# Attention with a raw buffer for each weight, batch 0 kept in SBUF, and the output additions and the low part of ctx on other engines

**Profiler page.** One profiled execution on the slowest core, in us unless ns is written; L12 is line 12 of the kernel. 1 busy time (PEld: TensorE's weight loads), 2 busy tenths in 40 slices (PEclk: granted clock), 3 DMA queues, 4 the chain that ended last, 5 costly groups with the idle time before them and its releaser, 6 DMA issues. The chain is left out here.

```text
span 2801.1 us, 48035 instructions
## 1 busy us (share of the span) xinstructions
PE 2467.6 (88%) x14872; PEld 1934.6 (69%) x14872; DVE 2061.3 (74%) x3444; ACT 1262.8 (45%) x2315; POOL 1412.3 (50%) x1225
## 2 busy tenths in 40 slices
PE   3658998889888988898889879999983999999997
PEld 1336666666666666666666658878773999999997
DVE  3348877888778878887878763666656888888885
ACT  2324444444444444444444433333322666666664
POOL 0034555455545554545455534434332777777774
PEclk7879999999999999999999989999996999999999
DMA  8686666677666667766766622001014999999996
GB/s 249 251 221 171 158 174 169 171 161 171 170 170 160 170 168 172 176 155 167 171 177 169 158 69 106 16 31 45 0 46 167 266 269 268 267 265 269 268 269 123
DMA packets 189337, 477.74 MB, mean 171 GB/s; under 512 B 46800, under 2 KB 66640, under 8 KB 180048
## 3 DMA queue, kind: packets, MB, share of 16 engines
q1 hardware_dynamic: 118496, 385.44, 50.5%
q0 software_dynamic: 28672, 67.13, 10.9%
q10 hardware_dynamic: 42096, 24.25, 3.0%
HBM read 396.63 MB, written 80.08 MB: 170 GB/s over the span
## 5 line engine op out<-in xcount | busy, mean ns | idle before, releaser
L556 POOL TENSOR_TENSOR qrot<-prod 128x512 f32<-128x512 f32 x128 | 162.3, 1291 | 505.9 <-DVE prod L906 505.9
L650 ACT ACTIVATE attn<-ps_s,nmax 128x512 f32<-128x512 f32 x256 | 175.2, 687 | 345.5 <-DVE nmax L922 345.5
L1652 POOL DMA_INDIRECT out<-y_e,rows x128 | 226.3, 1768 | 96.9 <-DMA out<-y_e,rows 43.2
L595 POOL TENSOR_TENSOR qcut<-qrot,qcut 128x512 fp32r<-128x512 f32 x192 | 255.5, 1360 | 0.0
L838 PE MATMUL ps_t<-attnT,kv 128*128 128x512 f32 x512 | 239.1, 610 | 0.7 <-ACT attnT L659 0.7
L952 DVE MAX8 top<-left 128x8 f32<-128x512 f32 x304 | 210.2, 691 | 19.8
L765 PE MATMUL ps_q<-xs,wq 128*128 128x512 f32 x768 | 189.2, 396 | 24.8 <-DMA xs<-via_xs 24.8
L954 DVE MATCH_REPLACE8 left<-top,left 128x512 f32<-128x512 f32 x288 | 194.8, 676 | 0.0
L765 PEld LDWEIGHTS ps_q<-xs,wq 128*128 128x128 f32 x768 | 147.2, 192 | 56.9 <-issue 24.3
L799 PE MATMUL ps_q<-qcut,w 128*128 128x512 f32 x576 | 174.8, 443 | 13.1 <-POOL qcut L595 11.7
L922 DVE TENSOR_REDUCE nmax<-ps_s 128x1 f32<-128x512 f32 x256 | 173.5, 686 | 14.5 <-PE ps_s L123 9.2
(11 more groups left out here) (240 smaller groups left out, 7441.6 us busy)
## 6 DMA issues: line engine op xcount, KB each, us to landing
xs<-via_xs SPq DMA_DIRECT2D x256, 512.0 KB, 6.3
idxr<-via_idxh SPq DMA_DIRECT2D x512, 132.0 KB, 5.3
raw_g<-in_w_gate SPq DMA_DIRECT2D x64, 512.0 KB, 6.1
raw_u<-in_w_up SPq DMA_DIRECT2D x64, 512.0 KB, 7.9
raw_d<-in_w_down SPq DMA_DIRECT2D x64, 512.0 KB, 5.7
idx<-in_idx SPq DMA_DIRECT2D x16, 528.0 KB, 7.9
via_xs<-xs SPq DMA_DIRECT2D x4, 2048.0 KB, 6.4
via_lutgu<-w_gu ACTq DMA_DIRECT2D x16, 352.0 KB, 3.1
```

Source lines behind the costliest of these rows:

```text
L556: pool.tensor_tensor(qrot[:, t, :], prod[:, 2 * t, :], prod[:, 2 * t + 1, :], ALU.add)\
L595: pool.tensor_tensor(qcut[:, 1, t, :], qrot[:, t, :], qcut[:, 0, t, :], ALU.subtract)\
L650: act.activation(attn[:, j, :], ps_s[j % 2][:, :], ACT.Exp, bias=nmax[:, b % 2, j:j + 1], accum_out=esum[:, b % 2, j:j + 1]).then_inc(s["e ...
L1652: pool.indirect_dma_start(a["acc"][:, :], bass.IndirectOffsetOnAxis(ap=rows[:, qq, n:n + 1], axis=0), y[:, qq % 2, n, :], None, compute_op ...
```

**Starting point.**

| | before |
|---|---|
| median of 3 runs | 2804.39 us (2799.49 to 2809.17) |
| profiled execution, its own time | 2802.86 us |
| its span in the trace | 2801.1 us |
| TensorE matmul (PE) busy | 2467.6 us, 88% of the span |
| TensorE weight load (PEld) busy | 1934.6 us, 69% |
| VectorE (DVE) busy | 2061.3 us, 74% |
| ScalarE (ACT) busy | 1262.8 us, 45% |
| GpSimd (POOL) busy | 1412.3 us, 50% |

**Computes.**

```python
def _L0_xattn_ref(hidden_q, kv_c, Wq, w_kc_q, w_kc_kv, W_qr, W_kr, Wo):
    q_hk = (hidden_q @ Wq.T).reshape(Bv, Sv, H, K)
    q_big = jnp.einsum('bshk,hkq->bshq', q_hk, w_kc_q)
    q_big = _apply_rope(q_big, sin_q[None, :, None, :], cos_q[None, :, None, :])
    kv_r = _apply_rope(kv_c, sin_k[None], cos_k[None])
    q_r = jnp.einsum('bshq,hqr->bhsr', q_big, W_qr)
    k_r = jnp.einsum('bld,hdr->bhlr', kv_r, W_kr)
    scores = jnp.einsum('bhsr,bhlr->bhsl', q_r, k_r)
    attn = jax.nn.softmax(scores, axis=-1)
    ctx_c = jnp.einsum('bhsl,bld->bhsd', attn, kv_r)
    ctx_lat = jnp.einsum('bhsd,hkd->bhsk', ctx_c, w_kc_kv)
    ctx = ctx_lat.transpose(0, 2, 1, 3).reshape(Bv, Sv, H * K)
    return ctx @ Wo.T
...
x = x + jnp.tanh(g_xattn[0]) * _L0_xattn_ref(_layernorm(x, axis=-1), ctx_512, ...)
x = x + jnp.tanh(g_ffn[0]) * _L0_ffn_ref(_layernorm(x, axis=-1), ...)
x = x + jnp.tanh(g_xattn[1]) * _L1_xattn_ref(ctx_512, _layernorm(x, axis=-1), ...)
x = x + jnp.tanh(g_ffn[1]) * _L1_ffn_ref(_layernorm(x, axis=-1), ...)
```

**Patch.** Each of wq, wc, w1 and w2 gets a raw buffer of its own, and the next head's are fetched early in the head before. The stage in front works through the batches in the order 1, 2, 3, 0, leaves batch 0's tokens in the buffer that attention reads, and prepares wq and wc of head 0; its tables lie in buffers of late heads, whose weights are therefore fetched later. Of the four output additions of a unit, two become a scaled copy by ScalarE into `prod` and an addition by GpSimd (`copy_out`, `put_out`). The second ScalarE copy of ctx goes, and VectorE makes the low part straight from PSUM (`ctx_low`). VectorE also makes the low part of w2, and its order within a unit is another.

```diff
-        xs = sb("xs1", [P, 2, 2, KT, SEQ], F32R)
+        ORDER = (1, 2, 3, 0)
+        other = sb("xs_other", [P, 2, KT, SEQ], F32R)
+        xs = (other, head0["xs"])
...
+            sp.dma_start(idx0, a["idx"][0]).then_inc(s_small, 16)
+            for b in ORDER:
...
+            sp.wait_ge(s_idx0h, 1)
+            sp.dma_start(head0["raw_q"], a["wq"][0]).then_inc(s_small, 16)
+            sp.dma_start(head0["raw_c"], a["wc"][0]).then_inc(s_small, 16)
...
+            for w, raw in (("wq", "raw_q"), ("wc", "raw_c")):
+                pool.tensor_tensor(head0[w][:, 1, :], head0[raw], head0[w][:, 0, :], ALU.subtract)
...
+                if n == 0:
+                    act.wait_ge(s_rope, 6)
+                    weights(BATCH - 1)
+                    act.wait_ge(s_small, 144)
+                    for w, raw in (("wq", "raw_q"), ("wc", "raw_c")):
+                        act.activation(head0[w][:, 0, :], head0[raw], ACT.Copy).then_inc(s_once, 1)
...
-        xs = sb("xs", [P, 2, KT, SEQ], F32R)
-        raw = {m: sb("raw_" + m, [P, DIM]) for m in "ab"}
-        wq = sb("wq", [P, 2, KT * HK], F32R)
-        wc = sb("wc", [P, 2, 4 * P], F32R)
+        xs, wq, wc = (head0[m] for m in ("xs", "wq", "wc"))
+        raw = {"q": head0["raw_q"], "c": head0["raw_c"], "1": sb("raw_1", [P, D_CQ]), "2": sb("raw_2", [P, DIM])}
...
-        out_bank = (ps_t[2], ps_t[0], ps_t[1], ps_q)
+        out_bank = (*ps_t, ps_q)
...
-        SHARES = ((0, 6), (6, 7), (7, 10)), ((10, 16), (16, 17), (17, 20)), \
-                 ((20, 26), (26, 27), (27, 30)), ((30, 36), (36, 37), (37, 2 * ROUNDS + 3))
+        SHARES = ((0, 3), (3, 5), (5, 7), (7, 10)), ((10, 13), (13, 15), (15, 17), (17, 20)), \
+                 ((20, 23), (23, 25), (25, 27), (27, 30)), ((30, 33), (33, 35), (35, 37), (37, 2 * ROUNDS + 3))
...
-            load(raw["b"][:, :], a["wq"], 0, "b_in")
-            tokens(0, 0)
-            load(raw["a"][:, :], a["wc"], 0, "a_in")
+            load(raw["1"][:, :], a["w1"], 0, "w_in")
             sp.dma_start(rot[:, :, :], a["rot"]).then_inc(s["rot_in"], 16)
             replicate(0, 0)
-            sp.wait_ge(s["b_lo"], 1)
-            load(raw["b"][:, 0:D_CQ], a["w1"], 0, "b_in")
+            tokens(1, 1)
+            load(raw["2"][:, :], a["w2"], 0, "w2_in")
             load(aff[:, :], a["aff"], 0, "aff_in")
             replicate(0, 1)
-            tokens(1, 1)
 
             def body(h):
                 more = not (isinstance(h, int) and h == HEADS - 1)
                 for b in range(BATCH):
                     u = h * 4 + b
-                    if b == 0:
-                        sp.wait_ge(s["a_lo"], h * 2 + 1)
+                    if b == 0 and more:
+                        need(sp, s["idx_cast"], h)
                         stand(sp)
-                        load(raw["a"][:, :], a["w2"], h, "a_in")
-                        if more:
-                            need(sp, s["idx_cast"], h)
-                            stand(sp)
-                            load(idx[:, :], a["idx"], h + 1, "idx_in")
-                    if b == 1 and more:
-                        sp.wait_ge(s["b_lo"], h * 2 + 2)
-                        stand(sp)
-                        load(raw["b"][:, :], a["wq"], h + 1, "b_in")
-                    if b == 2 and more:
-                        sp.wait_ge(s["a_lo"], h * 2 + 2)
-                        stand(sp)
-                        load(raw["a"][:, :], a["wc"], h + 1, "a_in")
+                        load(idx[:, :], a["idx"], h + 1, "idx_in")
                     if b < 2 or more:
                         replicate(h + (b + 2) // BATCH, (b + 2) % BATCH)
-                    if b == 3 and more:
-                        sp.wait_ge(s["b_lo"], h * 2 + 3)
+                        tokens(u + 2, (b + 2) % BATCH)
+                    if b == 0 and more:
+                        sp.wait_ge(s["w_lo"], h * 3 + 1)
                         stand(sp)
-                        load(raw["b"][:, 0:D_CQ], a["w1"], h + 1, "b_in")
-                    if b < 2 or more:
-                        tokens(u + 2, (b + 2) % BATCH)
+                        load(raw["q"][:, :], a["wq"], h + 1, "w_in")
+                        load(raw["c"][:, :], a["wc"], h + 1, "w_in")
+                        load(raw["1"][:, :], a["w1"], h + 1, "w_in")
+                    if b == 1 and more:
+                        sp.wait_ge(s["w2_lo"], h + 1)
+                        stand(sp)
+                        load(raw["2"][:, :], a["w2"], h + 1, "w2_in")
...
-            def ctx_low(u):
-                pool.wait_ge(s["ctx_evac"], u * 2 + 2)
-                pool.tensor_tensor(ctx[:, 1, :], ctx_raw[:, :], ctx[:, 0, :], ALU.subtract).then_inc(s["ctx_lo"], 1)
-
-            low_part(wq, "b", 1)
-            low_part(wc, "a", 1)
+            def put_out(u, b):
+
+                for j in range(2):
+                    pool.wait_ge(s["o_copy"], u * 2 + j + 1)
+                    need(pool, s["o_put"], u * 2 - 6)
+                    xt = x_sb[:, b * SEQ_T + j, :]
+                    pool.tensor_tensor(xt, prod[:, 4 + j, :], xt, ALU.add).then_inc(s["o_put"], 1)
...
                     for t in range(QT):
                         query_low(u, t)
+                    if b == 3 and more:
+                        low_part(wq, "q", h * 4 + 3)
+                        low_part(wc, "c", h * 4 + 4)
                     if not first:
-                        ctx_low(u - 1)
-                    if b == 3 and more:
-                        low_part(wq, "b", h * 2 + 3)
-                        low_part(wc, "a", h * 2 + 3)
-                        low_part(w1, "b", h * 2 + 4)
+                        put_out(u - 1, (b - 1) % 4)
                     if b == 1 and more:
                         cast_indices(h)
                     lut_add(h, b)
                     if not last:
                         ab_add(u + 1)
+                        if b == 3:
+                            low_part(w1, "1", h * 4 + 5)
                         c_add(u + 1)
 
             loop(pool, body)
-            ctx_low(UNITS - 1)
+            put_out(UNITS - 1, 3)
...
-                act.activation(ctx_raw[:, :], ps_t[1][:, :], ACT.Copy).then_inc(s["ctx_evac"], 1)
                 act.activation(ctx[:, 0, :], ps_t[1][:, :], ACT.Copy).then_inc(s["ctx_evac"], 1)
+
+            def copy_out(u, b):
+
+                act.wait_ge(s["recip"], u + 1)
+                for j in range(2):
+                    act.wait_ge(s["o_full"], u * 4 + j + 1)
+                    need(act, s["o_put"], u * 2)
+                    act.activation(prod[:, 4 + j, :], out_bank[j][:, :], ACT.Copy, scale=rsum[:, b % 2, j:j + 1])\
+                        .then_inc(s["o_copy"], 1)
...
-            high_part(wq, "b", 1, "q_full", 0)
-            high_part(wc, "a", 1, "cc_full", 0)
-            high_part(w1, "b", 2, "qp_full", 0)
             evac_q(0)
+            high_part(w1, "1", "w", 16, "qp_full", 0)
 
             def body(h):
                 for b in range(BATCH):
                     first = isinstance(h, int) and u == 0
                     last = isinstance(h, int) and u == UNITS - 1
                     more = not (isinstance(h, int) and h == HEADS - 1)
-                    if b == 1:
-                        high_part(w2, "a", h * 2 + 2, "o_full", h * 16)
-                    if b == 3 and more:
-                        high_part(wq, "b", h * 2 + 3, "q_full", h * 4 + 4)
-                        high_part(wc, "a", h * 2 + 3, "cc_full", h * 8 + 8)
                     query_high(u, 0)
                     if not first:
                         evac_back(u - 1)
                     query_high(u, 1)
                     evac_lut(u)
                     query_high(u, 2)
+                    if b == 1:
+                        high_part(w2, "2", "w2", h * 16 + 16, "o_full", h * 16)
+                    if b == 3 and more:
+                        high_part(wq, "q", "w", h * 48 + 64, "q_full", h * 4 + 4)
+                        high_part(wc, "c", "w", h * 48 + 64, "cc_full", h * 8 + 8)
                     if not first:
                         evac_ctx(u - 1)
                     evac_qp(u)
-                    if b == 3 and more:
-                        high_part(w1, "b", h * 2 + 4, "qp_full", h * 4 + 4)
+                    if not first:
+                        copy_out(u - 1, (b - 1) % 4)
                     exps(u, b, (0, 1))
                     if not last:
                         evac_q(u + 1)
                     exps(u, b, (2, 3))
                     if b == 1:
                         act.wait_ge(s["aff_in"], h * 16 + 16)
-                        need(act, s["kept_made"], h)
-                        act.activation(tanh[:, :], aff[:, :], ACT.Tanh, scale=0.5 * AFF_SCALE)\
+                        need(act, s["aff_out"], h * 16)
+                        act.activation(kept[:, :], aff[:, :], ACT.Tanh, scale=0.5 * AFF_SCALE)\
                             .then_inc(s["tanh_done"], 1)
```

(189 more changed lines are left out.)

1 line of the change is left out of this document (removed).

**Forecast.** TensorE was taken to set the attention stage's pace; 93 + 30 + 15 = 138 us saved gave 2666 us, 8 times in 10 between 2630 and 2715 us.

**Effect.** Faster: a run takes 2.7% less time than it did.

The kernel after the change takes 2728.47 us (median of 4 runs, 2722.07 to 2728.86) against 2803.27 us before: a ratio of 0.9726, with a 95% interval from 0.9703 to 0.9749. It is 75 us faster; 138 us had been forecast (2666 us against 2804 us).

What follows compares the result with a forecast made beforehand.

Steps and rivals of the forecast that it cites:

- the wait for w1: First term, boundary between heads: weights fetched three units ahead save 15 x (5.0 + 1.2) = 93 us of TensorE standing still.
- VectorE's new order delays the low part of qp: Inside the attention stage: the condition under which the gain would be less than 138 us; no size given.
- The wait for the low part of ctx: Second term, attention stage: one copy and one VectorE subtraction replace three operations; 30 us counted of TensorE's 38.9 us wait.
- the output additions moved to ScalarE and GpSimd: Attention stage: moving two off VectorE relieves the engine following TensorE most closely, but was given nothing extra.
- The start: Third term, start of attention: first tokens, wq and wc already on chip save 15 us; first w1 was waited for 10.8 us.
- The slower case: Each unit: copies before the exponentials, with GpSimd additions, delay it 3.8 us, 243 us in all, giving 2909 us; slower 0.04.
- TensorE is then nearly always busy: Attention stage after the change: the reason given why the gain would not exceed 138 us.

**Why the prediction missed: the jump back of VectorE's loop.**

**The main cause.** The attention stage works through 64 units, one for each head and batch, four to a head, and VectorE's program loops over the heads. With that loop in a better place the change gives 159 us; as it stands, a new wait takes 84 us of them back. After the change the loop begins and ends, by chance, at such a place in instruction memory that its first instructions are no longer there when VectorE jumps back; they are fetched again by DMA, with five packets of 8 KB of instructions in each head. At 13 boundaries of heads VectorE stood still for 7.6 us on average, the low part of ctx, which it now makes, came late, and TensorE waited 60.7 us for it; its matmuls right behind such a wait lasted 0.63 us instead of 0.40 us. With eight tiny instructions put in front of the loop the kernel took 2645.0 us instead of 2728.5 us, and the fetches were gone (in the traces 79 of the 86 us between the two lie between the ends of the first and the last unit; the rest was not followed); with 119 put in front of the loop of the kernel before, which had no such fetches, they appeared, and it took 2835.7 us instead of 2804.2 us. The loop that was fetched again has 275 records of VectorE in one pass, the one before the change, which was not, has 285: its place decides, and not its length alone.

"Runtime: NRT & Kernel Launch" of the Trainium skill (Instruction fetch mechanics) says that a taken branch whose target is outside the small window of instructions held forces a DMA fetch before execution goes on. The trace agrees: 6.2 us from branch to the next instruction, with one packet in between. The same section of the Trainium skill gives 16 KiB blocks for refills; VectorE's packets here are 8,192 bytes, and the measurement decides. By that section's 512 instructions in 32 KiB such a packet is an estimated 128 instructions, so the 275 of one pass reach into three packets or into four, depending on where the loop starts. The second stop of 2.5 us, right behind the first instruction, says that the loop began one instruction ahead of a boundary: by the estimate it reached into four packets (1 + 128 + 128 + 18), and eight instructions further on into three (121 + 128 + 26). How many packets VectorE holds at a time was not measured.

**The step that failed.** The prediction counted 6.2 us at each of 15 boundaries of heads, 93 us in all, for the wait for w1, and took it that with w1 fetched early nothing else would be waited for there. The wait for w1 did go: the unit that had it, the last of a head, fell from 27.6 to 20.7 us. But the unit behind it, the first of the next head, rose from 21.3 to 27.5 us, so the two together fell by 0.8 us. With the loop moved by eight instructions they take 42.1 us instead of 49.0 us. Less gain was forecast for the case that VectorE's new order delays the low part of qp. That was the right engine for the wrong reason: inside the loop TensorE waited 5.3 us in 1160 us for the low part of qp and 59.3 us for that of ctx, and with VectorE's first two steps of a unit put back in the old order the kernel took 2724.7 us, with gaps of 7.9 us.

**Point by point.**
- The wait for w1, forecast at 93 us: a buffer for w1 alone gave 65 us. Of the 6.2 us that were forecast for a boundary, the unit that had the wait gave 5.4 us, and the next two units took 1.2 us back; why they grew was not tried.
- The wait for the low part of ctx, forecast at 30 us, and nothing for the output additions moved to ScalarE and GpSimd: too small. With the loop moved by eight instructions a head takes 83.7 us against 88.5 us with the buffer for w1 alone, and 16 heads x 4.8 us is 76 us. With the buffer alone TensorE still waited 34 us for ctx in 1160 us, and 29 us for the low parts of queries and q and for the copied transposes; with the loop moved it waited 19 us in such a stretch, and not for ctx. Which of the moved additions, the shorter ctx path and the new order brings how much was not tried apart.
- The start, forecast at 15 us: the first query product began at 160.8 instead of 177.3 us, 16.5 us earlier, and the first unit ended 13 us earlier. This term was about right.
- The sum of 138 us was near the 159 us that the change gives with VectorE's loop in a better place (2645.0 against 2804.2 us), but in part by luck: the first term was too large and the second too small. The 84 us taken back were in none of its terms.
- The slower case, that two copies by ScalarE and two additions by GpSimd delay each unit by 3.8 us: no. Units without the gap are 20.6 to 21.0 us long against 21.1 to 22.7 before, and ScalarE's exponentials still wait 270 us in all for VectorE's maxima.
- "TensorE is then nearly always busy" holds once the gap is gone: 1134.8 of 1160 us, against 1081.7 us with it.

**What to carry to other kernels.**

When engines run loops, look after each change at the packets of the instruction queue on the profile's page and at waits marked "issue" on the first instruction of a loop: 32 packets became 97 here, and ending that was worth 84 us of 2728. Shifting a loop by a few cheap instructions in idle time tells in one run whether its place is the cause, and may be the mend. A removed wait is worth what the next one behind it leaves over, so a change should be judged by the length of whole periods (here heads, 92.7 to 89.8 to 83.7 us), not by the wait that went.

**What the runs showed of the hardware.**

- VectorE's jump back took 0.3 us from the branch to the loop's first instruction where that was still held, and 3.5 to 6.5 us where it was fetched, with a second stop of 2.0 to 3.4 us soon behind it, for the next packet. With the DMA engines 96% busy the first fetch took 6.2 us, with 52% 3.6 us; in both the instruction followed 1.8 us after its packet's start. The second stops in these two places, with the DMA engines 1 to 3% busy, were 2.5 and 2.0 us.
- The one-hot instruction of VectorE (128 x 4224, bf16) rose from 1.48 to 1.84 us in the median, and GpSimd's subtraction for the queries (128 x 512) from 1.36 to 1.53 us in the mean, with the same shapes: in the new order GpSimd makes this subtraction during 84% of the one-hot instructions' time, before during 44%. After the change the 14 one-hot instructions during which GpSimd was idle took 1.32 us, the other 50 1.84 us in the median. The cause was not tried.
